# Attention: row loads six units apart from the stores, two result tiles, and a new place in SP's queue

## The diff under test

`x_out` and its semaphore become two, used in turn. The relu waits for the store before last instead of the last one. The load of a stream's next rows is issued in unit u for the stream of u-3 instead of u+3, that is six units later. In SP's queue the load and the store now stand between the write of queries and the read of mixes, where before they stood between the read of mixes and the read of queries.

```diff
--- before.py
+++ after.py
@@ -600,7 +600,7 @@
         recips = sb("recips", [P, BLOCKS, PACK])
         o_dense = sb("o_dense", [P, PACK, HF])
         mixed = sb("mixed", [P, PACK, GROUPS, F])
-        x_out = sb("x_out", [P, G4, PACK, F])
+        x_out = [sb(f"x_out{s}", [P, G4, PACK, F]) for s in range(2)]
         psP = psum("psP", [P, 2, 512])
         psO = psum("psO", [P, HALVES, 512])
         psS = psum("psS", [P, RING, 512])
@@ -614,7 +614,7 @@
         x_turned = sem("x_turned")
         x_ready = sem("x_ready")
         out_ready = sem("out_ready")
-        stored = sem("stored")
+        stored = [sem("stored0"), sem("stored1")]
         qr_done = sem("qr_done")
         qr_copied = sem("qr_copied")
         q_out = sem("q_out")
@@ -634,7 +634,7 @@
         o_out = sem("o_out")
         o_in = sem("o_in")
         res_added = sem("res_added")
-        sems = xt_in + q_in + [x_turned, x_ready, out_ready, stored, qr_done, qr_copied, q_out, v_done, v_spread,
+        sems = xt_in + q_in + stored + [x_turned, x_ready, out_ready, qr_done, qr_copied, q_out, v_done, v_spread,
                                s_done, max_done, diag_ready, shifted, exp_done, mix_done, o_copied, recip_done,
                                normed, turned_back, o_out, o_in, res_added]
 
@@ -646,11 +646,12 @@
                 sp.dma_start(xt[s][:, :, half, :], src).then_inc(xt_in[s], 16)
         XT = 32
 
-        def store_out(sp, row):
+        def store_out(sp, row, slot):
 
             for half in range(2):
                 dst = att_dram[bass.ds(row + half * G4 * PACK, G4 * PACK), :].rearrange("n (e f) -> e n f", f=F)
-                sp.dma_start(dst, x_out[64 * half:64 * half + 64].rearrange("p g s f -> p (g s) f")).then_inc(stored, 16)
+                sp.dma_start(dst, x_out[slot][64 * half:64 * half + 64].rearrange("p g s f -> p (g s) f")) \
+                  .then_inc(stored[slot], 16)
         STORE = 32
 
         def write_q(sp, s, ring):
@@ -893,21 +894,23 @@
                     if u + 2 < units:
                         sp.wait_ge(qr_copied, 2 * (u + 1))
                         write_q(sp, stream(u + 2), (u + 2) % Q_RING)
+                    k = u - 3
+                    if k >= 3 and first(k) and step(k) + 1 < STEPS:
+                        sp.wait_ge(x_turned, turned(k))
+                        load_xt(sp, stream(k), (step(k) + 1) * STEP + stream(k) * CHUNK)
+                    if u >= LAG and is_out(u - LAG):
+                        sp.wait_ge(out_ready, outs(u - LAG))
+                        store_out(sp, step(u - LAG) * STEP + stream(u - LAG) * CHUNK + BEHIND, outs(u - LAG - 1) % 2)
                     if 0 <= u - 2 < added:
                         if u > 2:
                             sp.wait_ge(res_added, u - 2)
                         sp.wait_ge(o_out, O_OUT * (u - 1))
                         read_o(sp, u % 2)
-                    if u >= LAG and is_out(u - LAG):
-                        sp.wait_ge(out_ready, outs(u - LAG))
-                        store_out(sp, step(u - LAG) * STEP + stream(u - LAG) * CHUNK + BEHIND)
-                    if u + 3 < units and first(u + 3) and step(u + 3) + 1 < STEPS:
-                        sp.wait_ge(x_turned, turned(u + 3))
-                        load_xt(sp, stream(u + 3), (step(u + 3) + 1) * STEP + stream(u + 3) * CHUNK)
                     if u + 2 < units:
                         sp.wait_ge(q_out, Q_OUT * (u + 1))
                         read_q(sp, (u + 2) % Q_RING, u % 2)
-                sp.wait_ge(stored, STORE * outs(added - 1))
+                for k in range(2):
+                    sp.wait_ge(stored[k], STORE * len(range(k, outs(added - 1), 2)))
                 sp.wait_ge(o_out, O_OUT * added)
                 sp.wait_ge(o_in, O_IN * added)
                 for k in range(2):
@@ -1010,9 +1013,10 @@
                     if u is not None and u >= LAG:
                         dve.wait_ge(res_added, u - LAG + 1)
                         if is_out(u - LAG):
-                            if outs(u - LAG - 1):
-                                dve.wait_ge(stored, STORE * outs(u - LAG - 1))
-                            dve_relu(dve, x_out, out_ready)
+                            n = outs(u - LAG - 1)
+                            if n >= 2:
+                                dve.wait_ge(stored[n % 2], STORE * (n // 2))
+                            dve_relu(dve, x_out[n % 2], out_ready)
                         else:
                             dve_relu(dve, x[u % X_RING], x_ready)
                     u = at(b, mixed_at)
```

## The program it belongs to

```python
def _interact(x, wq, wv, wr):            # x: rows x 39 x 64, 8 heads of 8
    q = jnp.einsum('bfe,oe->bfo', x, wq).reshape(b, f, H, d)
    v = jnp.einsum('bfe,oe->bfo', x, wv).reshape(b, f, H, d)
    scores = jnp.einsum('bihd,bjhd->bhij', q, q) / d ** 0.5
    attn = jax.nn.softmax(scores, axis=-1)
    out = jnp.einsum('bhij,bjhd->bihd', attn, v).reshape(b, f, e)
    return jax.nn.relu(out + jnp.einsum('bfe,oe->bfo', x, wr))
...
for i in range(ATT_LAYERS):              # 3
    att = _interact(att, att_wq[i], att_wv[i], att_wr[i])
```

## Baseline

| what | before |
|---|---|
| median of 3 runs | 4565.57 us (4565.13 to 4568.37) |
| the profiled execution's own time | 4564.26 us |
| its span in the profile | 4562.1 us |
| PE busy | 4109.3 us (90%) |
| PE weight loads (PEld) busy | 3513.3 us (77%) |
| DVE busy | 2778.4 us (61%) |
| POOL busy | 2367.3 us (52%) |
| ACT busy | 2091.8 us (46%) |
| hardware DMA queue q1 | 910980 packets, 470.03 MB, 43.5% of 16 engines' span |

### Its profile

How to read it: one execution, slowest core, us unless ns; L and a number is a source line. 1 busy time by engine, 2 the same in 40 slices (tenths; PEclk the granted TensorE clock), 3 DMA queues, 4 the chain that set the end, 5 groups by cost and what they waited for, 6 DMA issues and landing times. The chain is left out here.

```text
span 4562.1 us, 142159 instructions
## 1 busy us (share of the span) xinstructions
PE 4109.3 (90%) x60031; PEld 3513.3 (77%) x60031; DVE 2778.4 (61%) x3887; ACT 2091.8 (46%) x3553; POOL 2367.3 (52%) x2143
## 2 busy tenths in 40 slices
PE   0899999798989999899999999999998996999998
PEld 0788889677777777777777777777777775998998
DVE  1455545376767767677776767767676774333332
ACT  0233333255555555555555555555555553333332
POOL 4777775165656656565665656656565662000000
PEclk9899999899999999999999999999999998999999
DMA  5222221256566665656666575665656556001000
GB/s 196 49 56 45 48 56 38 54 137 145 137 146 137 142 144 140 144 138 146 138 142 144 140 148 137 147 140 137 141 140 146 136 144 217 23 22 45 22 22 1
DMA packets 928564, 505.22 MB, mean 111 GB/s; under 512 B 703860, under 2 KB 876868, under 8 KB 921460
## 3 DMA queue, kind: packets, MB, share of 16 engines
q1 hardware_dynamic: 910980, 470.03, 43.5%
q0 software_dynamic: 13728, 14.08, 2.3%
q10 hardware_dynamic: 3296, 13.12, 0.7%
HBM read 301.44 MB, written 195.53 MB: 109 GB/s over the span
## 5 line engine op out<-in xcount | busy, mean ns | idle before, releaser
L1031 POOL TENSOR_TENSOR m_diag<-m,minus_diag 117x468 fp32r<-117x468 f32 x1440 | 1561.3, 1088 | 1138.7 <-DVE m L985 1091.0
L926 PE MATMUL psS<-q_heads,q_bd 128*117 128x156 f32 x8640 | 1509.4, 310 | 127.0 <-DMA q_heads<-q_rows 112.4
L926 PEld LDWEIGHTS psS<-q_heads,q_bd 128*117 128x117 f32 x8640 | 1269.4, 183 | 377.5 <-issue 237.4
L985 DVE TENSOR_REDUCE m<-psS 117x12 f32<-117x468 f32 x1440 | 904.1, 633 | 728.4 <-PE psS L926 703.5
L1050 ACT ACTIVATE e_sb<-psS 117x468 f32<-117x468 f32 x1438 | 789.7, 563 | 692.8 <-PE psS L934 678.1
L934 PE MATMUL psS<-m_diag,ones_block 117*117 117x468 f32 x1438 | 705.1, 490 | 67.4 <-POOL m_diag L1031 58.6
L725 ACT ACTIVATE v_sb<-psP,is_sample 117x512 f32<-117x512 f32 x810 | 497.9, 685 | 242.3 <-PE psP L704 242.3
L954 PEld LDWEIGHTS psO<-e_sb,v_sb 117*32 117x32 f32 x34432 | 410.1, 112 | 182.5 <-issue 180.7
L378 PE MATMUL dnn_ps<-dnn_xT,dnn_w_part 128*128 128x256 f32 (+1 forms) x3840 | 499.6, 291 | 52.6 <-PEq L91 52.6
L225 POOL DMA_INDIRECT dnn_x<-in_table,dnn_rows_now x325 | 449.4, 1383 | 185.1 <-issue 96.6
L378 PEld LDWEIGHTS dnn_ps<-dnn_xT,dnn_w_part 128*128 128x128 f32 (+1 forms) x3840 | 482.2, 197 | 69.2 <-issue 53.2
(11 more groups left out here) (68 smaller groups left out, 3201.9 us busy)
## 6 DMA issues: line engine op xcount, KB each, us to landing
q_heads<-q_rows SPq DMA_DIRECT2D x1080, 78.0 KB
o_rows<-o_back SPq DMA_DIRECT2D x267, 312.0 KB, 2.8
q_rows<-qr SPq DMA_DIRECT2D x540, 117.0 KB, 2.5
q_bd<-q_rows SPq DMA_DIRECT2D x810, 78.0 KB
o_dense<-o_rows SPq DMA_DIRECT2D x534, 117.0 KB
xt<-x_rows SPq DMA_DIRECT2D x180, 117.0 KB
att_rows<-x_out SPq DMA_DIRECT2D x174, 117.0 KB
x_rows<-dnn_x SPq DMA_DIRECT2D x16, 1248.0 KB, 4.6
```

Of the source, the lines that this page charges most:

```text
L926: last = nc.tensor.matmul(psS[0:T, b % RING, j * HC:(j + 1) * HC], q_bd[u % Q_RING][:, hf, g].rearrange("p s f -> p (s f)"), q_heads[u % Q ...
L985: nc.vector.tensor_reduce(m[:, b % RING, :], psS[0:T, b % RING, 0:HALF * HC].rearrange("p (h f) -> p h f", h=HEADS), AX_X, ALU.max).then_i ...
L1031: nc.gpsimd.tensor_tensor(m_diag[:, b % RING], m[:, b % RING, :].unsqueeze(2).to_broadcast([T, HEADS, F]), minus_diag[0:T, :].unsqueeze(1) ...
```

## Forecast, written ahead of the run

TensorE bounds most attention units, SP's serial queue six of every eighteen. At the plain units' pace the stage would be about 130 us shorter; some 85%, 110 us, was taken, giving 4,455 us, between 4,400 and 4,530.

## Measured

Run time went down by 2.8%.

The kernel after takes 4434.5 us (median of 8 runs, 4426.11 to 4443.82) against 4562.94 us of the kernel before in the same comparison (median of 8 runs): 128.4 us less, a ratio of 0.972 with a 95% interval of 0.9708 to 0.9732.

A forecast was written before the change was run, and what follows sets the result against it.

The forecast's parts named there:

- What bounds the kernel: Attention stage: TensorE bounds most units, SP's serial queue the six of eighteen with store and load, 12.75 against 10.1 us.
- a clause on stretched issues: One-transfer units: 11 us at today's stretched issues, less when DMA is busy 0.66 rather than 0.74 of the time.
- A unit with one transfer takes about 11 us: Units with a store or load alone: 13.5 minus 1.4, minus a filled gap of about 1 us, that is 11 us.
- The pause of SP is filled at no cost: SP's queue: store or load goes where SP waited anyway for written mixes, filling about 1 us, adding no bytes or work.
- case for a slower kernel: SP's queue: store ahead of the mixes read waits for relu, twelve units run at 11 us; 4,590 us; slower: chance 0.07.
- The second result tile gives nothing of its own: DVE's relu: the second tile ends its wait for the previous store, but was given no gain of its own.
- The sum: Attention stage, roughly 2,860 us: about 130 us shorter at 18.0 PE records per us throughout; 110 us taken as gain.
- the 85%: Share of the stage's about 130 us taken as gain, 110 us, because twelve units now carry one transfer each.
- the plain pace: PE's rate in units without row traffic, 18.0 records per us, against 15.7 in double units and 17.2 over the long stretch.
- The clock came back as forecast: PE's granted clock, mean 0.93 in the double units, would no longer fall; part of the 110 us, not sized separately.

## Looking back

### Why the prediction was right, and where its terms were off

The main cause: in the six of every eighteen units that held both a store and a load, SP's serial queue took longer than PE's work, and PE waited for the queries that SP reads last. SP issued for 11.0 of 12.6 us there and waited 1.3 us for the write of mixes to land, while all other units took 10.0 us at PE's pace. The change shortened just these: units with a store now take 11.1 us and all others still 10.0 us, and 87 units times 1.5 us are some 130 us, the measured 128.4 us (4562.94 to 4434.5 us). In the stage's long stretch 79 us of the 130 us are less idle time of PE, and 51 us are the same matmuls at a higher granted clock (0.97 before, 1.00 after). Loads moved six units away, alone, made the kernel 86 us faster (ratio 0.982). The new place in SP's queue, alone, made it 84 us faster (0.982). Together with the second tile they give 2.8% (measured on another chip), less than the sum of 3.6%, as one expects of two moves that relieve the same queue.

**What bounds the kernel.** The prediction put the limit in the units with both transfers on SP's serial queue, by SP's timeline and by PE's 110.7 us of waiting for queries. The wait fell to 4.7 us. It was right that this queue was the place. (It said that SP issues there without a pause; the unit that it read has one of 1.3 us before the read of mixes, the gap that it then fills.) But it priced the issue times, 1.3 to 1.4 us a transfer, and left the traffic to a clause on stretched issues. With the loads cut to 16 pieces of 468 and still issued, the kernel was 59 us faster; with the loads left out, 103 us. When ACT issued the loads instead, SP issued 2.15 us less in a unit with a store, and only 20 us were gained. So the loads' traffic cost 59 to 85 us and SP's issuing of them 20 to 44 us, by which of the two is taken away first.

The traffic acts at least in part through SP. The reads of queries behind the load took 5.85 us to issue with the full load ahead of them and 4.71 us with the small one. And in the units with a store, the time from the write of mixes to the read that waits for it was 5.0 us with ACT's loads and 4.1 us with no loads, with SP issuing equally long. This time had a second side, which the prediction did not foresee: it was 3.2 us in a kernel with the old transfers, and grew to 4.1 us in those without a load in these units, so that of 2.1 us less issuing the unit kept 1.2 us. Why it grows stays open.

**A unit with one transfer takes about 11 us.** This was right for a store (11.10 us), but partly by luck: the prediction built it from SP's time alone, and SP now issues for only 9.5 us of it. In just these units PE turns a stream's new rows and waits for ACT to take them out, 0.6 and about 0.25 us, which the prediction left out; with the 10.0 us of the other units that makes 10.85 us of PE's own, so the unit has come near PE's pace. It was too much for a load, which is free in its new place (9.97 us). With the loads moved to other units but left behind the read of mixes, their units took 10.34 us, and with no loads at all 10.26 us, for they follow the store units and catch up with these. So a load apart from a store costs about 0.1 us of a unit in these profiles even when it isn't in SP's pause, and at most some 0.3 us by the two kernels' times (4530 and 4511 us).

**The pause of SP is filled at no cost.** Half right: the place is worth about what the prediction gave it, but not in the way that it gave. SP's wait for the write of mixes to land fell from 308.3 to 125.8 us over the stage, yet its waits for DVE rose (205.0 to 239.5 us for `o_back`, and 44.7 us for the relu), and a unit with a store still has 1.6 us in which SP issues nothing. What fell is the time to issue, 11.0 to 9.5 us a unit. With the new place alone it fell by 0.8 us, as the unit did, above all because the seven reads of queries took 4.8 us to issue instead of 5.9. And there is a cost: with the store ahead of it, the read of mixes is issued 4.0 us behind the write instead of 3.2 us in these units, and DVE's wait for it rose from 29.6 to 124.7 us. This was the prediction's case for a slower kernel, at 4,590 us. The delay is there but smaller than what it buys: with the store alone put back behind the read of mixes, DVE waited 25 us, PE waited for queries again (82.5 us), and the kernel was about 31 us slower than with the whole change, by its ratio to the kernel before of 0.9787 against 0.972 (the two were measured on different chips, so the size is rough).

**The second result tile gives nothing of its own.** Right: alone it left the time where it was (ratio 1.0, 0.999 to 1.001), though DVE had waited 49 us for the last store. That zero needn't carry over to the whole change: with one tile and the loads moved away or left out, DVE's wait for the last store was 81 and 85 us. Whether the second tile matters once the other two moves are in was not run.

**The sum.** The prediction took some 130 us as the stage's loss against the pace of the plain units and 85% of it, 110 us, as the gain, and so came to 4,455 us, 20 us above the measured time. The mis-sized term is the 85%: the stage got all of it, 17.2 records per us before and 18.0 after. Two things fit the difference: units with a load cost nothing at all, where the sum let all twelve carry a cost, and the plain pace had been read from a window in which the clock was 0.97. The clock came back as forecast, from a mean of 0.97 to 1.00 over the long stretch. Store units still take 1.1 us more than the others, some 95 us in all, but most of that is PE's own: 0.6 us of turning rows and about 0.25 us of waiting for ACT to take them out, as before. What remains is 0.2 to 0.3 us a unit, some 20 us over the stage by an estimate from these numbers. Moving the store back does not recover it.

### What to carry to other kernels

Where one queue issues a unit's transfers in order, sum its time over the fullest unit, not over the stage, and place transfers that nobody waits for in different units and in pauses that the queue has anyway. What such a transfer cost here was its issue time, the slower issuing of all behind it, and the later landing of a write that a read waits for. Giving it to another engine's queue saved the first and little of the rest (20 us of 103). Before what is left is called the queue's, look for work that only these units have. A wait that stands large in the profile on an engine off the path, like DVE's 49 us for the last store, can be worth nothing.

### What was not expected of the hardware

- The number of pieces did not set the issue time of a transfer here: two loads of 468 pieces each took SP 1.48 us to issue, and two of 16 pieces 1.43 us. But the seven transfers behind them took 5.85 against 4.71 us.
- The write of mixes landed later in units in which SP had less to issue: the read that waits for it followed after 3.2 us in the kernel with the old transfers, after 4.1 us with no loads at all, and after 5.0 us with loads of twice 117 KB issued by ACT instead. The cause stays open.
- The two chips differ by 1.2% on the same kernel (4,563 and 4,616 us), and it is not in all units alike: plain units took 9.99 us on one and 10.00 us on the other, units with a store 12.60 and 13.02 us (the latter in the kernel with two tiles). Why these take longer on the second chip stays open.
